# Row maxima of attention batches 0 and 1 placed between the last blocks of the first FFN, in a fused FFN, attention, FFN kernel

### What is the reference?

```python
x = x + 0.5 * ffn(layernorm(x), ...)      # x: (16, 256, 128) f32, 4096 tokens
x = x + attn(layernorm(x), ...)
x = x + 0.5 * ffn(layernorm(x), ...)

def ffn(x, gate_w, gate_b, w0, b0, w1, b1, w2, b2):       # E, TOP_K, D, H = 8, 2, 128, 256
    logits = xt @ gate_w.T + gate_b
    top_v, top_i = jax.lax.top_k(logits, TOP_K)
    h0 = einsum('td,ehd->eth', xt, w0) + b0[:, None, :]
    h1 = einsum('td,ehd->eth', xt, w1) + b1[:, None, :]
    act = h0 * silu(h1)
    out_all = einsum('eth,edh->etd', act, w2) + b2[:, None, :]
    return sum over the two chosen experts of softmax(top_v) * out_all

def attn(x, Wq, Wk, Wv, Wo, bo):          # 16 heads of 4; only the left 64 features enter
    left = x[..., :64]
    q, k, v = (left @ W.T for W in (Wq, Wk, Wv))
    att = softmax(einsum('nqhd,nkhd->nqkh', q, k) / sqrt(8), axis=2)
    return einsum('nqkh,nkhd->nqhd', att, v).reshape(N, S, 64) @ Wo.T + bo
```

### Which lines change?

Rows and maxima of batches 0 and 1 leave the attention steps, which now begin with step 2. In the last 11 blocks of the first FFN (`ROWS = -11`) each block has three units (`A_BLOCK = 3`): two row matmuls in each of three places of PE's block, and three maxima around DVE's two products. The 32 early units share one PSUM bank, bank 5 (`EARLY_ROWS`), so the turned inputs of the last ten blocks all use bank 4, and the second products of blocks 26 to 31 share one bank. The preparation of batches 0 to 3 is moved ahead into the blocks (rem, pieces and operands for 0 to 2 alone); batch 4 is prepared wholly in step 3, and POOL has an order of its own for what steps 0 to 3 held (`pool_first_steps`). The seventh group's search is set four to five units sooner, with its normalization on DVE. Block 46 is turned before the last values of batch 15 and copied by ACT before `act_oT`. The bookkeeping of the two shared PSUM banks (`misc_uses`, `misc_free`) follows the new order and is left out here, as are `act_before`, `dve_before` and `pe_before`, which only read the new tables.

```diff
@@ def by_act(g)                 (router: which groups ScalarE normalizes)
-        return GROUPS <= g < 2 * GROUPS - 1
+        return GROUPS <= g < 2 * GROUPS - 2
@@ def experts
-    TWO_BANKS = range(21, ONE - 14), range(ONE + 14, first_block(PARTS))
+    TWO_BANKS = range(21, ONE - 20), range(ONE + 14, first_block(PARTS))
+    def turned_bank(q):
+        return XT[0] if q in range(ONE - 10, ONE) else XT[q % 2]
@@ def pe_x
-        wait(pe, xT_done, q - 1)
+        for before in [i for i in range(q) if turned_bank(i) == turned_bank(q)][-1:]:
+            pe.wait_ge(xT_done, before + 1)
@@ def pe_first(pe, q, rows=nothing)
             mm.then_inc(h_ready, 1)
+            if k == 0:
+                rows(0)
@@ def pe(pe, q, own, rows=nothing)
-        if q in own:
-            pe_first(pe, q)
-        if q + AHEAD in own:
+        if q in own:
+            pe_first(pe, q, rows)
+        if q + AHEAD in own and q + AHEAD != ONE:
             if some(q + AHEAD)[1] and q + AHEAD not in expert:
                 pe_experts(pe, q + AHEAD)
             pe_x(pe, q + AHEAD)
+        rows(1)
         if q - Y_LAG in own:
             pe_second(pe, q - Y_LAG)
+        rows(2)
@@ def dve_act(dve, q, maxima=nothing)
+        maxima(0)
         for k in range(CH):
             dve.wait_ge(silu_done, CH * q + k + 1)
             nc.vector.scalar_tensor_tensor(...)
+            maxima(k + 1)
@@ def attention
+    EARLY_ROWS = 5
-    BEFORE = dict(marks=-30, stats0=-15, stats1=-13, norm0=-13, xT0=-12, project0=-11, rem0=-10, piece0=-9, norm1=-10,
-                  xT1=-9, pieces0=-7, operands0=-5, project1=-4, rem1=-3, piece1=-2)
+    MARKS = -30
+    READY = 4
+    STATS, NORM, TURN, PROJECT = (-20, -17, -14, -9), (-18, -15, -11, -6), (-17, -14, -10, -5), (-16, -12, -7, -1)
+    REM, PIECE, OUT, OPERANDS = (-15, -11, -6), (-14, -10, -5), (-13, -9, -3), (-13, -8, -3)
+    TURN_MAX, SEND_MAX = -4, -2
+    ROWS, A_BLOCK = -11, 3
@@ def run_steps
-        for s in range(NB + 2):
+        for s in range(2, NB + 2):
             step(eng, s, s % 4)
@@ when a batch is prepared inside the steps, and the seventh group's search
+    SOON = dict(moments=3, variance=4, norm=9, xT=11, project=15)
+    LATER = dict(moments=6, variance=7, norm=10, xT=12, project=15)
+    FOURTH = dict(moments=0, variance=0, norm=2, xT=4, project=6, rem=7, piece=8)
+    def prepared(s, name, k):
+        if name in ("rem", "piece"):
+            return [READY] if (s, k) == (3, FOURTH[name]) else [s + 1] if k == 0 and s + 1 != READY and valid(s + 1) else []
+        bs = [b for b in (s + 1, s + 2) if valid(b) and b >= READY and s == (3 if b == READY else b - 2)]
+        return [b for b in bs if k == (FOURTH if b == READY else LATER if b < 8 else SOON)[name]]
-    LAST_SEARCH = dict(logits=11, best=12, index=12, tanh=13, pick=13, weights=14, positions=15, placed=15)
+    LAST_SEARCH = dict(logits=7, best=7, index=8, tanh=8, pick=9, weights=10, positions=11, placed=11)
+    LAST_TURNED = dict(turned=5, route_xT=6)
+    def row_bank(n):
+        return SA[n % len(SA)] if n >= UR * 2 else EARLY_ROWS
@@ the POOL program of the first steps
+    def pool_first_steps(pool):
+        pool_piece2(pool, 3)
+        pool_gathers(pool, 4)
+        pool_combine(pool, 4)
+        pool_gathers(pool, 5)
+        pool_rstd(pool, 4)
+        pool_combine(pool, 5)
+        pool_bias(pool, 4)
+        pool_rstd(pool, 5)
+        pool_piece2(pool, 4)
+        pool_gathers(pool, 6)
+        pool_bias(pool, 5)
+        pool_gathers(pool, 7)
+        pool_combine(pool, 6)
     def pool_step(pool, s, sl):
+        if s < READY:
+            return
@@ DVE, steps (the seventh group is normalized on DVE)
-            if u == 2:
+            if u == (1 if g == GROUPS - 2 else 2):
                 route["dve_variance"](dve, GROUPS + g)
+            if u == 3 and g == GROUPS - 2:
+                route["dve_norm"](dve, GROUPS + g)
@@ rows and maxima between the blocks
+    def early_row(n, i):
+        at = (n - ROWS) * A_BLOCK + i
+        return divmod(at, UR) if ROWS <= n < 0 and at < 2 * UR else None
+    def pe_early_rows(pe, n, i):
+        if early_row(n, i):
+            b, k = early_row(n, i)
+            for j in range(2):
+                pe_rows(pe, b, b, k, j)
+    def dve_early_max(dve, n, i):
+        if early_row(n, i):
+            b, k = early_row(n, i)
+            dve_max(dve, b, k)
+            if k == UR - 1:
+                dve_m(dve, b)
@@ def pool_before: gathers, sums, rstd and bias of batches 0 to 3 (before: 0 and 1, and the gathers of 2 and 3)
+        pool_first_steps(pool)
@@ def sp_before
+        for b in range(READY - 1):
+            if n == OUT[b]:
+                if b == 0:
+                    sp.wait_ge(kq_zeroed, 16 * NB)
+                sp_pieces(sp, b)
+            if n == OPERANDS[b]:
+                sp_operands(sp, b, b)
+        if n == SEND_MAX:
+            sp_max(sp, 0, 0)
@@ the end of the attention on PE and ACT
     def pe(pe):
         run_steps(pe, pe_step)
+        blocks["pe_experts"](pe, LAST)
+        pe.wait_ge(exp_done, NH * NB)
+        blocks["pe_x"](pe, LAST)
         for kc in range(2):
             pe_values(pe, NB - 1, HG - 1, kc)
-        blocks["pe_experts"](pe, LAST)
     def act(act):
         run_steps(act, act_step)
+        blocks["act_xT"](act, LAST)
         act_oT(act, NB - 1, 1)
@@ first_ffn
-            blocks["pe"](pe, q, own)
+            blocks["pe"](pe, q, own, lambda i: early_rows(pe, q - own.stop, i))
-            blocks["dve"](dve, q, own, pick)
+            blocks["dve"](dve, q, own, pick, lambda i: early_maxima(dve, q - own.stop, i))
```

More of the change, by code:

```diff
@@ L152, in macaron @@
                                gate_b=gate_b, b0=b0T, b1=b1T),
-                          (wqk, wv, wo, bo_sb), x_rows, kq_dram, ps, route, blocks, attn["before"], attn_loaded, kq_zeroed)
+                          (wqk, wv, wo, bo_sb), x_rows, kq_dram, ps, route, blocks, attn["before"], attn["rows"], attn["maxima"], attn_loaded, kq_zeroed)
         with ExitStack() as late:
@@ L784, in act, with dve_act @@
             act_y(act, q - Y_LAG)
-    def dve_act(dve, q):
+    def dve_act(dve, q, maxima=nothing):
         part, at = block_part(q)
@@ L814, in dve_to, with dve @@
         nc.vector.tensor_tensor(m["weight"][:, q % IR], m["more"][:, q % 2], weights[:, :, 0], ALU.add).then_inc(to_ready, 1)
-    def dve(dve, q, own, between):
+    def dve(dve, q, own, between, maxima=nothing):
         if q in own:
-            dve_act(dve, q)
+            dve_act(dve, q, maxima)
         between(q)
@@ L994, in use_at @@
     def use_at(name, g):
-        return search_at(name, g) if name in SEARCH else AT[name]
+        if name in SEARCH:
+            return search_at(name, g)
+        return LAST_TURNED[name] if g == GROUPS - 2 and name in LAST_TURNED else AT[name]
     def turn(s, k):
@@ L1065, in pe_rows @@
                     wait(pe, ones_in, 32 * (b + 1))
-            if not first(n, len(SA)):
-                wait(pe, max_done, n - len(SA) + 1)
+            before = [i for i in range(max(n - len(SA), 0), n) if row_bank(i) == row_bank(n)]
+            if before:
+                wait(pe, max_done, before[-1] + 1)
         r, at = divmod(2 * pair + j, HH)
-        mm = pe.matmul(ps[:, SA[n % len(SA)], j * S:(j + 1) * S], half(qa[sl], r)[:, at, qc * P:(qc + 1) * P],
+        mm = pe.matmul(ps[:, row_bank(n), j * S:(j + 1) * S], half(qa[sl], r)[:, at, qc * P:(qc + 1) * P],
                        half(ka[sl], r)[:, at, :], start=True, stop=True, tile_position=(r * P // 2, 0))
@@ L1110, in pe_project @@
             pe.wait_ge(attn_loaded, 16 * 5)
-        misc_free(pe, b - BATCH["project"], bank, "project")
+        misc_free(pe, s, bank, k)
         pe.matmul(ps[:, bank, 0:S], wqk[:], xT[:], start=True, stop=True)
@@ L1150, in pe_step @@
                 pe_mT(pe, s - 1)
-            if k == AT["xT"] and valid(s + 2):
-                pe_xT(pe, s + 2)
+            for b in prepared(s, "xT", k):
+                pe_xT(pe, b, s, k)
             if k == AT["otok1"] and valid(s - 3):
@@ L1160, in pe_step @@
                 pe_otok(pe, s - 2, 0)
-            if k == AT["project"] and valid(s + 2):
-                pe_project(pe, s + 2)
+            for b in prepared(s, "project", k):
+                pe_project(pe, b, s, k)
             for kc in range(2):
@@ L1246, in act_step @@
                 act_mT(act, s - 1)
-            if k == 11 and valid(s + 2):
-                act_xT(act, s + 2)
+            for b in prepared(s, "xT", k):
+                act_xT(act, b)
             if k == 9 and valid(s - 3):
                 act_oTs(act, s - 3)
[L1251 to L1254, removed]
+            for b in prepared(s, "project", k):
+                act_project(act, b)
+            for b in prepared(s, "piece", k):
+                act_piece1(act, b)
             g, u = turn(s, k)
-            if u in range(5, 5 + TG):
```

(27 more changed lines are left out.)

135 lines of the change are left out of this document (73 added, 62 removed).

### Where does the old version spend its time?

One profiled execution on the slowest core, in us unless ns is written; L12 is line 12 of the kernel. 1 busy time (PEld: TensorE's weight loads), 2 busy tenths in 40 slices (PEclk: granted clock), 3 DMA queues, 4 the chain that ended last, 5 costly groups with the idle time before them and its releaser, 6 DMA issues.

```text
span 635.1 us, 14479 instructions
## 1 busy us (share of the span) xinstructions
PE 541.5 (85%) x4465; PEld 371.1 (58%) x4465; DVE 415.1 (65%) x1578; ACT 367.1 (58%) x867; POOL 374.0 (59%) x458
## 2 busy tenths in 40 slices
PE   3439999999998888989898988999989999999940
PEld 2338888899897333434343434343336888989930
DVE  6946656523334978889898888988723674544516
ACT  2105454445553158887878787877774555556520
POOL 3778755870140766656788886635235667766640
PEclk9999999999999559999999999999996999999975
DMA  8877537585453323322323332321023556555429
GB/s 270 265 227 247 181 113 250 187 275 175 161 170 96 84 79 92 91 74 72 86 63 88 85 101 67 87 82 46 15 85 102 168 178 215 179 187 167 155 81 353
DMA packets 69546, 90.47 MB, mean 142 GB/s; under 512 B 11712, under 2 KB 49568, under 8 KB 69472
## 3 DMA queue, kind: packets, MB, share of 16 engines
q1 hardware_dynamic: 55360, 67.09, 33.7%
q0 software_dynamic: 8640, 17.97, 9.4%
q10 hardware_dynamic: 5472, 4.49, 2.2%
HBM read 35.13 MB, written 31.74 MB: 105 GB/s over the span
## 4 chain that ended last, share of the span: by engine, by line
PE 48%; DVE 15%; POOL 11%; issue 9%; DMA 6%; ACT 6%; SPq 5%; ACTq 0%; POOLq 0%; DVEq 0%
PE ps L722 19%; PE ps L736 9%; DVE attn_nm L1369 7%; PE ps L1084 5%; PE ps L1053 4%; POOL x_rows L468 3%; PE ps L711 3%; POOL attn_yg L1277 2%; ACT attn_pt L1187 2%; DMA experts_x<-x_rows 2%; POOL route_rstd L300 2%; PE ps L1124 2%; DMA attn_qa<-kq_pieces 1%; SPq L851 1%; POOL y_tokens L829 1%
## 5 line engine op out<-in xcount | busy, mean ns | idle before, releaser
L1369 DVE TENSOR_REDUCE attn_nm<-ps 128x2 f32<-128x512 f32 x256 | 166.1, 683 | 21.1 <-PE ps L1069 19.9
L468 POOL DMA_INDIRECT x_rows<-route_xn,route_rows x128 | 126.3, 986 | 79.0 <-DVE route_rows L452 43.3
L1187 ACT ACTIVATE attn_pt<-ps 128x512 f32<-128x512 f32 x256 | 145.8, 593 | 42.8 <-PE ps L1053 41.6
L722 PE MATMUL ps<-experts_xT,experts_w 128*128 128x256 f32 x680 | 168.1, 391 | 0.0
L793 DVE SCALAR_TENSOR_TENSOR experts_act<-ps,route_cols,experts_silu 128x256 f32<-128x256 f32 x170 | 81.2, 483 | 128.6 <-ACT experts_silu L757 128.0
L722 PEld LDWEIGHTS ps<-experts_xT,experts_w 128*128 128x128 f32 x680 | 124.6, 193 | 14.8
L757 ACT ACTIVATE experts_silu<-ps,route_cols 128x256 f32<-128x256 f32 x170 | 80.2, 473 | 74.3 <-PE ps L722 71.8
L1053 PE MATMUL ps<-attn_qa,attn_ka 64*128 64x256 bf16 x512 | 98.0, 280 | 12.9 <-ACT attn_pt L1187 12.5
L1069 PE MATMUL ps<-attn_ka,attn_qa 64*128 64x256 bf16 x512 | 100.2, 292 | 10.0 <-DVE attn_nm L1369 6.0
L736 PE MATMUL ps<-w_table,experts_act 128*128 x680 | 99.6, 282 | 1.0 <-ACT experts_y_tokens L769 0.7
L829 POOL DMA_INDIRECT y_tokens<-experts_y_tokens,experts_to x78 | 74.7, 958 | 36.4 <-ACT experts_y_tokens L774 19.1
(11 more groups left out here) (173 smaller groups left out, 673.7 us busy)
## 6 DMA issues: line engine op xcount, KB each, us to landing
experts_w<-w_table SPq DMA_DIRECT2D x85, 256.0 KB, 2.7
experts_x<-x_rows SPq DMA_DIRECT2D x85, 132.0 KB
y_rows<-experts_y_tokens SPq DMA_DIRECT2D x46, 128.0 KB, 1.9
attn_qa<-kq_pieces SPq DMA_DIRECT2D x32, 156.0 KB
attn_ka<-kq_pieces SPq DMA_DIRECT2D x32, 144.0 KB
x_rows<-no_rows SPq DMA_DIRECT2D x24, 132.0 KB
kq_pieces<-attn_kqp SPq DMA_DIRECT2D x32, 96.0 KB
x_rows<-route_xn,route_rows POOLq DMA_INDIRECT x128
```

What stands on the lines that cost most here:

```text
L468: nc.gpsimd.indirect_dma_start(out=x_rows[REGION_OF[group_part(g)] % 2][:, :], out_offset=to, in_=xn[:, g % RX, t, :], in_offset=None).the ...
L722: mm = pe.matmul(ps[:, q % 2 * 2 + k, w * SLOTS:(w + 1) * SLOTS], m["w"][:, q % WR, at + k * P:at + (k + 1) * P], m["xT"][:, q % 2], start ...
L1187: nc.scalar.activation(pt[:, g % 2, j, :], ps[:, SBK[h % 2], :], ACT.Exp, scale=SCALE).then_inc(exp_done, 1)
L1369: nc.vector.tensor_reduce(nm[:, qc, 2 * pair:2 * pair + 2], ps[:, SA[(UR * b + k) % len(SA)], :].rearrange("p (j t) -> p j t", t=S), AX.X, ...
```

### How fast was the old version?

| | |
|---|---|
| median of 3 runs | 639.17 us (638.86 to 639.57) |
| the profiled execution | 637.28 us, span 635.1 us |
| PE busy | 541.5 us (85% of the span) |
| DVE busy | 415.1 us (65%) |
| POOL busy | 374.0 us (59%) |
| ACT busy | 367.1 us (58%) |
| the 256 row maxima, L1369 | 166.1 us busy, mean 683 ns |
| the chain that ended last | PE 48%, DVE 15%, POOL 11%, issue 9%, DMA 6%, ACT 6%, SPq 5% |

### What happened to the run time?

Change in run time: +2.0%.

The changed kernel takes 650.8 us (median of 3; 649.26 to 655.54) against 639.17 us: ratio 1.0198, 95% interval 1.0167 to 1.0230, slower by about 2%. The profiled execution, the fastest of the three, has a span of 647.1 us against 635.1 us, 12.0 us more. Busy times of whole engines hardly differ: most of the time is in gaps.

The account below looks back on a forecast made before the run. PE was taken to bound the FFN's last blocks, maxima and batch 1's operands steps 0 and 1. Terms -26.1 - 1.5 + 12 + 2.5 + 5 - 1.5 = -9.6 us gave 629.5 us, range 621 to 637.

Parts of the forecast that it names:

- the wait for batch 0's operands: In the first FFN's last blocks, before the first early row: the prediction had no term for it, 0 us.
- steps 2 to 5: Attention steps after the border: stalls expected in steps 3 to 5, as POOL loses 26 us for batches 4 to 7; +5 us.
- steps 0 and 1 gone, full clock behind them: Between FFN and step 2: the half-clock stretch goes, -26.1 us, and step 2 starts at full clock, -1.5 us.
- early units, and projections, in the blocks: Last 11 FFN blocks: 32 units at 1.1 us a block, +12 us; turning and projecting batches 2 and 3, +2.5 us.
- the attention's end: Around block 46: its earlier turn and the earlier search fill the 0.85 us gap and some more, -1.5 us.
- The strongest way to slower: Single bank and in-order waits hold 11 blocks 2.2 us each (+24 us), POOL starves steps 3 to 6 by 8 us; 0.07.

### Why was the prediction wrong?

The kernel became 2.0% slower (650.8 against 639.17 us); the prediction was 629.5 us, range 621 to 637 us. The main cause: the change sets the preparation of two batches so that their operands reach PE after their first row matmul is due, batch 0 inside the FFN and batch 4 in step 4, and both waits stop everything on PE (5.75 and 5.18 us, with half the granted clock behind each). With batch 0 prepared two blocks sooner, batch 4 prepared in the places of batches 5 to 7, and batches 4 to 7 taking the FFN results of batches 0 to 3, both waits were gone and the time was 0.94% under the kernel before (630.8 us, ratio 0.9906) and not 1.98% over it. The steps of the prediction that failed are the wait for batch 0's operands, which it put at nothing, and the 5 us for steps 2 to 5, which measured 11.6 us and had another cause.

The profiled executions add up as follows, in us, from the first silu or exp of each block and batch:

| | predicted | measured |
|---|---|---|
| steps 0 and 1 gone, full clock behind them | -27.6 | -23.9 |
| early units, and projections, in the blocks | +14.5 | +16.9 |
| wait for batch 0's operands in the FFN | 0 | +8.2 |
| steps 2 to 5 longer | +5 | +11.6 |
| the attention's end | -1.5 | -0.8 |
| sum | -9.6 | +12.0 |

The row of the wait is 8.0 to 9.8 us in the six other kernels that keep it, as the wait itself (5.4 to 6.3 us) and the stretch at half the clock behind it differ between executions.

**The removed steps.** The prediction took 26.1 us from the first maximum to the row matmul behind the last wait, and 1.5 us of clock. From block 45 to the first exp it was 30.8 us before and 6.9 us after. Right in kind; the size was 3.7 us too large. Some 1.3 us of the difference is ACT's load of its table for exp: before, it lay inside PE's wait (227.93 to 229.21 us, with the first exp at 230.18 us); now the first exp waits for it, from 230.09 to 231.37 us. Block 45 also holds early row pairs and batch 3's projection now, work that the prediction had counted with the blocks. The rest was not taken apart. By the Trainium skill, "ScalarE: Activation LUTs", What ACT_TABLE_LOAD costs, a load is about 1283 ns, which the trace bears out, with a drain of about 1380 ns beside it, which the trace does not show: ACT's copy ended at 230.07 us, the load began at 230.09 us and exp at 231.38 us.

**The blocks.** Predicted +12 us, from a chain of row pair, maximum and handovers through one PSUM bank. The size was near (blocks 36 to 45 took 42.0 us and not 28.6 us, +13.4 us, and by block 35 another 3.5 us had gone, 1.1 us of it by block 24, within what executions differ by, and 2.4 us behind it, where the turns and projections of batches 0 and 1 now stand), but the mechanism was wrong, so that the near size is in part luck: with the early maxima cut from 0.68 to 0.22 us the same blocks took 42.0 us. PE itself is full. From the chain of the changed kernel, one block: start us, us, what.

```profile
190.64 1.06 PE ps L730 x4
191.70 0.32 PE ps L1113 x2
192.02 1.06 PE ps L730 x4
193.08 0.22 PE ps L719 x2
193.30 0.32 PE ps L1113 x2
193.62 0.64 PE ps L746 x4
194.32 0.50 PE ps L746 x4
194.87 0.32 PE ps L1113 x2
195.19 1.06 PE ps L730 x4
```

A block is 4.55 us (190.64 to 195.19 us) where it was 3.06 us. Three row pairs are 0.96 us of it. The rest is what each pair adds to the group of four f32 matmuls behind it: 1.06 us and not 0.87 us (half of 1.73 us for eight in a row) for the two groups of the hidden layer, and 0.64 us and not 0.45 us for the first four of the second product; three times 0.19 us make 0.57 us.

**Batch 0's operands.** This step was missing. The prediction never asked when the operands of the first early row land. The last piece was made at 163.1 us; SyncE then had two transfers of constant rows and three stores to issue, the stores landed at 168.6 us, four loads followed, and the last landed at 175.77 us: 12.6 us behind the piece, where PE reached the row at 170.0 us, 6.9 us behind it. The kernel before had the length of this path in its trace: batch 1's last piece was made at 218.27 us and its first row ran at 229.74 us, 11.5 us later. PE stood still for 5.75 us, and the next four f32 matmuls took 2.00 us where they take 1.06 us, in a window with a granted clock of 0.50. That is the lower of TensorE's two levels, 1.2 GHz against 2.4 GHz, as the Trainium skill has them in "TensorE: Matmul & The Clock Gate", Part 1; the trace agrees, as two turning matmuls (L719) took 0.43 us at 178.38 us, at half the clock, and 0.22 us at 183.82 us, with the clock back at 0.99. Preparing batch 0 two blocks sooner started block 36 7.6 us sooner and brought the ratio from 1.0198 to 1.0085.

**Steps 2 to 5.** Predicted: 5 us of stalls, because POOL loses time for its gathers. Measured: the first exp of batch 4 comes 70.9 us after batch 0's, and not 59.3 us. The amount of POOL's gathers is not what holds it: with those of batches 4 to 7 done ahead of the FFN's end the distance was 70.5 us and the ratio 1.0154 against 1.0198. It is the place of batch 4's preparation, packed into the first nine units of the step right ahead of its rows. The timelines of POOL and SyncE in the changed kernel show the chain:

```profile
247.25 0.74 POOL L1336 TENSOR_TENSOR attn_rstd<-attn_vare,neg_half 128x2 f32<-128x2 f32 x1
256.63 0.67 POOL L1351 TENSOR_TENSOR attn_kqp<-attn_rem,attn_kqp 128x256 bf16<-128x256 f32 x1
257.33 1.95 SPq L1521 DMA_DIRECT2D kq_pieces<-attn_kqp  x3
261.01 0.83 SPq L1538 DMA_DIRECT2D attn_ka<-kq_pieces  x1
263.62 0.82 SPq L1539 DMA_DIRECT2D attn_qa<-kq_pieces  x1
```

Step 3 begins at 245.0 us, the last piece is done at 257.3 us, the operands are in and the first row runs at 268.06 us: 23 us, in a step that took 14.3 us in the kernel before. About 1 us of it is POOL's order: ACT had the input of the last piece ready at 255.58 us, but batch 5's reciprocal standard deviation (rstd) stood ahead of it on POOL, and the piece began at 256.63 us. With batch 4 prepared in the places that batches 5 to 7 have, spread over the second half of step 2 and the start of step 3, and with that order on POOL turned round, the distance was 61.8 us and the time 9 us lower (ratio 1.0009 against 1.0154, both with the gathers done ahead). The place and the gathers are tied, though: in the changed kernel batch 4's sum is ready at 242.35 us, and the usual place for its statistics, some 5 to 6 us into step 2, comes at about 236 us. The usual place was tried only with rows that need no end of the FFN; with batch 4's own rows it was not tried. So what POOL adds to the loss is, apart from that order, not its amount of work but that the first gather cannot start before the FFN's last block is stored, at about 233 us.

Starting sooner helped little by itself: with batch 4 prepared at the first nine units of step 2, from batch 0's FFN results, its rows no longer waited (step 3 fell from 23.6 to 15.6 us), but step 2 grew from 13.6 to 18.0 us and step 4 from 16.9 to 18.9 us, for some 3 us in all (ratio 1.0153). How much of the 9 us is the earlier start, the spreading or the order on POOL and SyncE is not separated: no run had the gathers ahead and the packed place in step 2. With the usual place about 2.5 us of the 11.6 us are left, four steps each 0.3 to 0.8 us longer than before; their cause stays open.

**The end.** Predicted -1.5 us. The last two steps became 2.3 us shorter (the changed kernel is 12.8 us late at the first exp of batch 15 and 10.5 us late at the last exp); the chain before went through the search on DVE there, from 472.48 to 475.12 us, and the chain after does not. But 1.6 us came back: PE's reading of registers for block 46 now stands ahead of the turn and the last values, with 1.53 us of "issue" between the last exp and L719, where before it came behind 1.89 us of values, with 0.85 us of "issue". Both causes are read from the chains and the program's order; no run tested them.

**The strongest way to slower** was given as the single bank holding each block for 2.2 us and POOL starving the steps, 643 us, at a chance of 0.07. With the prediction's other terms that case adds up to 644.6 us. Its second half pointed at the right steps with the wrong cause; its first half was not what happened. The chance was too low for a change that makes eleven full PE blocks depend on a chain through DRAM whose length, 11.5 us in the kernel before, had not been set against its room.

### What carries over to other kernels?

When work is moved ahead into a stage whose engine is full, its own length is the smaller risk: follow the inputs of the first moved instruction back to where they are made, add up every step with its DMA round trips, and compare with the room that the new places leave. Here 12.6 us had to fit in about 7 us and 23 us in 14.3 us. The last part of both, from the last piece to the first row, could be read from the kernel before, where it took 11.5 us. Work that is put between the matmuls of a full PE costs more than its own time (here 1.5 us a block for 0.96 us of rows), and PE, which ran its matmuls in program order, held the whole block for one late operand (5.75 us).

### What did the runs show of the hardware?

- A gap costs PE twice. Behind 5.75 us without work the granted clock was 0.50 for the window from 175 to 180 us, and behind the 5.18 us wait for batch 4's operands 0.50 from 268 to 270 us.
- The second part of that cost differs between executions. With waits of 5.75, 5.59 and 5.49 us for batch 0's operands, in the changed kernel and in two that also gather batches 4 to 7 ahead of the FFN's end, the granted clock from 175 to 190 us was 0.82, 0.64 and 0.50, and the first silu of block 40 came 31.6, 33.9 and 35.3 us behind that of block 35.
- Two bf16 row matmuls between f32 groups took 0.32 us and lengthened each group behind them by 0.19 us, at a granted clock of 0.99 to 1.00.
- The time of a maximum on DVE could fall by two thirds (0.68 to 0.22 us) with no change in the length of the blocks: 41.98 us for nine blocks in both.
